# A third f32 product buffer in the first half of a four-layer graph network, placed in the unused message part of the node state

### Which function is being tuned?

```python
h = jnp.maximum(_layernorm(x, axis=-1), 0.0)
x = x + _L0_gnn_ref(h, adj, U, w_scale)

def _L0_gnn_ref(x, W, U, w_scale):
    Ws = 0.5 * (W + jnp.swapaxes(W, -1, -2))
    A = jax.nn.sigmoid(U @ U.T)
    K = Ws * A[None, :, :]
    deg = jnp.maximum(K.sum(axis=-1), EPS)
    d = jax.lax.rsqrt(deg)
    K = K * d[:, :, None] * d[:, None, :]
    return w_scale * jnp.einsum('bnm,bmc->bnc', K, x)
...
x = x + _L1_gnn_ref(...)   # attention over the graph
x = x + _L2_gnn_ref(...)   # message passing with a GRU
x = x + _L3_gnn_ref(...)   # normalized adjacency
```

### Which lines change?

The two product buffers in `scr` become three: the two as before, and as third the message channels of blocks 0 to 7 of `cat`, which nothing reads or writes in the first half. A product of 512 elements lies there as 8 pieces of 64, 130 elements apart. The buffers are taken in turn by the running number of the chunk over all graphs. The wait of `k_mul` for GpSimd is for the chunk three before. All three operations see each 128 columns as two pieces of 64.

```diff
-        k_f32_b = scr[:, 2048:3072].rearrange("p (s n) -> p s n", s=2)
+        k_f32_b = [scr[:, 2048 + 512 * s:2560 + 512 * s].rearrange("p (i c) -> p i c", c=C) for s in range(2)] \
+            + [cat[:, 0:8, 1:C + 1]]
...
-                act.activation(mat[:, n, m0:m1, 0, :],
-                               k_f32_b[:, ck % 2, 0:(m1 - m0) * P].rearrange("p (i c) -> p i c", c=P),
+                act.activation(mat[:, n, m0:m1, 0, :].rearrange("p i (t c) -> p i t c", t=2),
+                               k_f32_b[(b * NCH + ck) % 3][:, 0:2 * (m1 - m0), :].rearrange("p (i t) c -> p i t c", t=2),
                                ACT.Copy).then_inc(khi_done, 1)
...
                     pool.wait_ge(khi_done, b * NCH + (ck + 1))
-                    pool.tensor_tensor(mat[:, n, m0:m1, 1, :],
-                                       k_f32_b[:, ck % 2, 0:(m1 - m0) * P].rearrange("p (i c) -> p i c", c=P),
-                                       mat[:, n, m0:m1, 0, :], ALU.subtract).then_inc(klo_done, 1)
+                    pool.tensor_tensor(mat[:, n, m0:m1, 1, :].rearrange("p i (t c) -> p i t c", t=2),
+                                       k_f32_b[(b * NCH + ck) % 3][:, 0:2 * (m1 - m0), :].rearrange("p (i t) c -> p i t c", t=2),
+                                       mat[:, n, m0:m1, 0, :].rearrange("p i (t c) -> p i t c", t=2),
+                                       ALU.subtract).then_inc(klo_done, 1)
...
-                if not known(b, ck - 1):
-                    dve.wait_ge(klo_done, b * NCH + (ck - 1))
-
-                dve.scalar_tensor_tensor(out=k_f32_b[:, ck % 2, 0:w], in0=a_sum_b[:, ck % 2, 0:w],
-                                         scalar=0.5 * MAT_SCALE, in1=s_sig_b[:, ck % 2, 0:w], op0=ALU.mult,
+                if not known(b, ck - 2):
+                    dve.wait_ge(klo_done, b * NCH + (ck - 2))
+
+                dve.scalar_tensor_tensor(out=k_f32_b[(b * NCH + ck) % 3][:, 0:w // C, :],
+                                         in0=a_sum_b[:, ck % 2, 0:w].rearrange("p (i c) -> p i c", c=C),
+                                         scalar=0.5 * MAT_SCALE,
+                                         in1=s_sig_b[:, ck % 2, 0:w].rearrange("p (i c) -> p i c", c=C), op0=ALU.mult,
                                          op1=ALU.mult, accum_out=rsum[:, n, k:k + 1]).then_inc(kf_done, 1)
```

### Where does the old version spend its time?

How to read it: one execution, slowest core, us unless ns; L and a number is a source line. 1 busy time by engine, 2 the same in 40 slices (tenths; PEclk the granted TensorE clock), 3 DMA queues, 4 the chain that set the end, 5 groups by cost and what they waited for, 6 DMA issues and landing times. The chain is left out here.

```text
span 2546.0 us, 64968 instructions
## 1 busy us (share of the span) xinstructions
PE 2246.4 (88%) x26935; PEld 1794.3 (70%) x26935; DVE 1870.2 (73%) x4276; ACT 1452.5 (57%) x2842; POOL 474.3 (19%) x472
## 2 busy tenths in 40 slices
PE   4788888888887689999999989989999999999978
PEld 2466676666565577787787787787788778778758
DVE  5687687687685676886886887788688688688444
ACT  2876876866866472483474375267267258248204
POOL 2554554554552000000000000000000000000010
PEclk7888887897898889899899899899899999989986
DMA  5776776676775500440350260170071061052015
GB/s 153 214 222 179 212 222 180 211 221 178 213 218 168 174 2 18 141 142 2 126 174 1 89 211 2 48 252 2 34 232 35 26 214 62 18 180 79 2 73 145
DMA packets 210071, 323.03 MB, mean 127 GB/s; under 512 B 63346, under 2 KB 137202, under 8 KB 209778
## 3 DMA queue, kind: packets, MB, share of 16 engines
q1 hardware_dynamic: 209778, 318.88, 39.9%
HBM read 301.99 MB, written 16.84 MB: 125 GB/s over the span
## 5 line engine op out<-in xcount | busy, mean ns | idle before, releaser
L569 PE MATMUL acc<-vec,mat 128*128 128x130 f16 x4096 | 439.3, 225 | 30.7 <-DVE vec L1410 23.3
L1027 POOL TENSOR_TENSOR mat<-scr,mat 128x512 f16<-128x512 f32 (+3 forms) x320 | 358.8, 1124 | 377.2 <-ACT mat L799 377.0
L571 PE MATMUL acc<-vec,mat 128*128 128x65 f16 x4096 | 425.9, 196 | 0.0
L569 PEld LDWEIGHTS acc<-vec,mat 128*128 128x128 f16 x4096 | 381.0, 100 | 35.4 <-DVE vec L1410 24.7
L571 PEld LDWEIGHTS acc<-vec,mat 128*128 128x128 f16 x4096 | 372.7, 100 | 5.9
L637 PE MATMUL acc<-cat,scr 128*128 128x130 f16 x2048 | 354.7, 220 | 15.7 <-DVE scr L1337 15.7
L637 PE MATMUL acc<-vec,scr 128*128 128x130 f16 x2048 | 354.3, 220 | 0.0
L637 PE MATMUL acc<-vec_d,cols 128*128 128x130 f16 x2048 | 354.1, 219 | 0.0
L878 ACT ACTIVATE scr<-cols,s2st 128x512 bf16<-128x512 f32 x512 | 328.1, 714 | 5.8 <-PE acc L637 4.3
L837 ACT ACTIVATE mat<-tp 128x512 f16<-128x512 f32 x365 | 216.2, 597 | 159.7 <-PE tp L553 159.0
L1231 DVE SCALAR_TENSOR_TENSOR mat<-tp,mat 128x512 f16<-128x512 f32 x365 | 248.5, 689 | 64.3 <-ACT mat L837 46.0
(11 more groups left out here) (247 smaller groups left out, 4678.0 us busy)
## 6 DMA issues: line engine op xcount, KB each, us to landing
rows<-in_adj_dram SPq DMA_DIRECT2D x384, 512.0 KB, 4.8
cols<-in_adj_dram SPq DMA_DIRECT2D x96, 512.0 KB, 5.5
cols<-in_adj_dram SPq DMA_DIRECT2D x32, 384.0 KB, 4.8
rows<-in_adj_dram SPq DMA_DIRECT2D x32, 256.0 KB, 2.6
x_scratch<-xt SPq DMA_DIRECT2D x16, 512.0 KB, 4.1
v_scratch<-yred SPq DMA_DIRECT2D x8, 520.0 KB, 2.9
mat<-v_scratch SPq DMA_DIRECT2D x8, 520.0 KB, 5.5
cat<-in_x_dram SPq DMA_DIRECT2D x8, 512.0 KB, 4.3
```

What stands on the lines that cost most here:

```text
L569: pe.matmul(a[:, o:o + 2 * D], mat[:, j, i, 0, :], vec[:, j, :], start=(j == 0), stop=False, skip_group_check=True)
L571: ins = pe.matmul(a[:, o:o + D], mat[:, j, i, 1, :], vec[:, j, 0:D], start=False, stop=(j == NB - 1), skip_group_check=True)
L1027: pool.tensor_tensor(mat[:, n, m0:m1, 1, :], k_f32_b[:, ck % 2, 0:(m1 - m0) * P].rearrange("p (i c) -> p i c", c=P), mat[:, n, m0:m1, 0, : ...
```

### What were the times without the change?

| | |
|---|---|
| time, median of 3 runs | 2557.56 us (2553.94 to 2561.05) |
| the profiled execution's own time | 2547.89 us, span 2546.0 us |
| busy over the span | TensorE 88%, VectorE 73%, ScalarE 57%, GpSimd 19% |
| from 460 to 560 us, busy in 100 us | TensorE 87.14, VectorE 74.13, ScalarE 73.48, GpSimd 54.92; granted clock 0.85 |
| from 760 to 860 us, busy in 100 us | TensorE 76.65, VectorE 61.72, ScalarE 62.77, GpSimd 21.79; granted clock 0.90 |

### Faster or slower?

Change in run time: -1.3%.

The kernel with the third buffer takes 2523.60 us (median of 4 runs, 2519.09 to 2528.76), the kernel before 2555.75 us over 4 runs: ratio 0.9869, 95% interval 0.9851 to 0.9886. That is 32 us faster. The profiled execution spans 2517.3 us.

The account below looks back on a forecast made before the run. The prediction took TensorE, busy 87% of the first half and needing ScalarE's copies in order, as the limit. Of 28 us at most, about 10 us saved, up to 5 us given back: likeliest 2548 us, range 2530 to 2563 us.

Parts of the forecast that it names:

- the dense stretch brings nothing: First half, dense stretch: product done about 489.3 us, ScalarE took it at 490.45 us after the wide copy; buffer gains nothing.
- the count: First half, where GpSimd also adds the layer's result: about four times in seven graphs, 28 times 1 us, 28 us at most.
- the discount: TensorE, busy 87% of this part, needs ScalarE's copies in order: a third to a half counts as saved, about 10 us.
- The direction: Whole kernel: faster by over 0.3% chance 0.48, within 0.3% 0.34, slower by over 0.3% 0.18.
- the wait for GpSimd would go: VectorE at the product, 100 to 850 us: the third buffer removes most of the 66.9 us idle for GpSimd.
- much of it was hidden: First half: most of VectorE's 66.9 us wait for GpSimd to free the buffer is hidden.
- pieces of 64 elements in the node state cost nothing: VectorE's access in 64-element pieces costs the same: 686 ns against a best product of about 690.
- products would last longer: First half: earlier products overlap GpSimd's work more; mean already 847 ns where undisturbed ones take 690.
- The feared loss: First half: products and subtractions both last longer, low part 0.1 us later in most of 320 chunks: about 2580 us.
- Up to 5 us were given back: First half: if one product in ten is lengthened by 0.8 us where it matters, up to 5 us are lost again.

### Why was the prediction wrong?

**The main cause.** The kernel became 32 us faster (ratio 0.9869, interval 0.9851 to 0.9886) because the third product buffer took away idle time of ScalarE, which from chunk 14 of each graph on has no other: 32.7 us of idle time before its high parts in the trace of before, 2.7 us in the one of after, and a first half shorter by 29.8 us. With the third buffer kept and only the wait put back to the chunk two before, the kernel took 2556.84 us, the time of before (2556.74 us).

**Why two buffers made ScalarE wait.** VectorE's product and GpSimd's subtraction keep each other from running. A subtraction that began inside a product ended 1.70 to 1.72 us after the product's start in 98 of 99 cases, wherever it began, where an undisturbed subtraction took 1.16 us and a product 0.69 us. With two buffers the next product started 0.13 us after that, which fixed the pace at 1.84 us a chunk; and when another subtraction already stood in GpSimd's queue, it started before the product and the product took 1.5 to 1.6 us. ScalarE needs 2.0 us for a chunk with its widest copy (high parts at 370.43, 372.43 and 374.42 us), and there the pace is hidden, but 1.35 to 1.57 us where the copies are half or a quarter as wide, and there it ran dry. The high parts of the kernel before, with the copies between them:

```profile
378.19 0.74 ACT L799 ACTIVATE mat<-scr 128x512 f16<-128x512 f32 x1
...
379.19 0.72 ACT L807 ACTIVATE mat<-acc 128x512 f16<-128x512 f16 x1
...
379.76 0.76 ACT L799 ACTIVATE mat<-scr 128x512 f16<-128x512 f32 x1
...
380.75 0.53 ACT L807 ACTIVATE mat<-acc 128x256 f16<-128x256 f16 x1
...
381.11 0.78 ACT L799 ACTIVATE mat<-scr 128x512 f16<-128x512 f32 x1
...
383.22 0.63 ACT L799 ACTIVATE mat<-scr 128x512 f16<-128x512 f32 x1 [0.85 <-DVE scr L1156]
```

They stand 1.57 and 1.35 us apart, and the next one has to wait 0.85 us for its product. With the third buffer VectorE gets ahead during the wide copies and the lead covers the narrow ones. The test: with the subtraction halved in seven graphs the two-buffer kernel took 2509.56 us and the three-buffer kernel 2505.06 us, so the third buffer's 32 us shrank to 4.5 us.

The Trainium skill, SBUF — State Buffer, section Who interferes with whom, says that a VectorE instruction with two SBUF inputs contends with a GpSimd instruction that reads SBUF; it calls the pair of ports that the two share an exclusive lock, and says that the order of issue decides who blocks. The trace agrees: a subtraction that came second ended at the common 1.71 us, and a product that came second was stretched to 1.5 to 1.6 us. VectorE's sum, which has one of its inputs in PSUM, lasted 0.68 to 0.69 us whether GpSimd ran or not.

**The step that failed: the dense stretch brings nothing.** The prediction took a product that was done at 489.3 us and whose high part ScalarE began only at 490.45 us, after a wide copy, and concluded that the buffer brings nothing in the dense stretch. That is right at this chunk. It was then taken for all chunks but those with the adding of the layer's result, so their term in the sum was nothing, and they held the larger part of the gain. Graph 0 has no adding beside it, and from chunk 14 on ScalarE lost 2.93 us in it before and 0.23 us after. With the adding narrowed to 1 of 64 channels in seven graphs the two-buffer kernel took 2540.66 us and the three-buffer kernel 2515.25 us: 25 us of difference by the medians, 18 us by the spans of the profiled executions, with little adding left to collide with. In graphs 1 to 7 ScalarE's losses of the kernel before lie at chunks 17 to 19 and at 30 and 31, while the adding stands at chunks 4, 10, 18 and 28.

**The second step that failed: the count and the discount.** The prediction counted 28 collisions of 1 us with the adding and kept only a third to a half of them, about 10 us, because TensorE was busy 87% of this part. The 10 us is near what the adding was worth, 7 us by the medians (32 us with it, 25 us without most of it) and 11 us by the spans, but by luck, since two errors cancel. The count was too high: the adding at chunks 4 and 10 lies before chunk 14, where the buffer changed next to nothing, and graphs 1 to 7 lost 4.25 us each from chunk 14 on where graph 0, without any adding, lost 2.93 us, so the adding, together with all else that graph 0 lacks, made up 1.3 us a graph and not 4. The discount was wrong as well: none of ScalarE's loss was hidden, for 30.0 us less of it made the first half 29.8 us shorter. TensorE's share is an average, and it says nothing of which engine the chunks wait for; ScalarE's zero idle time outside these waits does. The size could have been read before the run from ScalarE's idle time from chunk 14 on, 32.7 us. Over all chunks ScalarE's waits for products are longer (120.0 us), but they fell by 27.8 us, nearly the time saved. In other runs the two moved together too: with two buffers and the halved subtraction the waits were 75.2 us and the kernel 47 us faster; with the wait put back 119.1 us, and no gain. With ScalarE's high part ahead of its wide copies they stayed at 121.8 us, and the 9 us lost there went with TensorE's waits for the copies.

**What was right.** The direction; that the wait for GpSimd would go (66.9 to 2.1 us); that much of it was hidden, though a little over half (66.9 us of waits, 32 us of gain) and not nearly all; that pieces of 64 elements in the node state cost nothing; and that products would last longer, 847 to 880 and 902 ns. The feared loss from that did not come: subtractions did not last longer (1288 ns before, 1285 and 1286 ns after), and VectorE had time to spare (busy 81% from 460 to 560 us of the kernel after), so that a product could wait inside its instruction where it had waited for the buffer. Up to 5 us were given back for it in the prediction: one product in ten of 320, 0.8 us longer, would be 25.6 us, the rest of the way to 5 us was not worked out, and the 2548 us, which are 2557.56 less 10, leave them out.

**The clock as another cause.** TensorE's granted clock rose with the change: its mean from the start to the last product is 0.85 before and 0.90 after. The traces settle what this did from chunk 14 on. These are the stretches from the high part of chunk 14 to that of chunk 39, two graphs of the kernel before (busy time of PE, PEld, DVE, ACT and POOL with their counts, then the granted clock and the DMA's share and rate):

```profile
257.84:307.87 50.03, 44.30 (x449) 31.56 (x447) 34.39 (x78) 45.80 (x103) 33.32 (x30) 0.83 0.78 242
...
737.23:787.26 50.03, 40.71 (x444) 28.87 (x442) 33.98 (x76) 45.80 (x103) 33.29 (x30) 0.91 0.63 196
```

And two of the kernel after:

```profile
160.80:206.85 46.05, 40.69 (x448) 29.39 (x445) 36.92 (x78) 45.61 (x103) 33.01 (x30) 0.89 0.84 256
...
711.73:758.42 46.69, 41.80 (x444) 30.40 (x442) 36.13 (x76) 45.90 (x103) 32.88 (x30) 0.83 0.68 213
```

At 0.83 and at 0.91 the kernel before needed the same 50.03 us (its graphs 1 to 7 took 50.03 to 50.22 us); at 0.89 and at 0.83 the kernel after needed 46.05 and 46.69 us. ScalarE was busy 45.6 to 45.9 us in all four, and what changed is its idle time. So at an equal clock of 0.83 the stretch is 3.3 us shorter, while the kernel before did not differ at all between 0.83 and 0.91 and the kernel after by 0.64 us between 0.83 and 0.89. The second half took as long as before (1762.3 and 1763.4 us). No run held the clock fixed, so a small part of the 32 us could still come from it. Its rise can be a consequence of the shorter stretches as well as a cause; that is not shown.

### What carries over to other kernels?

When one engine has no idle time but one wait, that wait can be worth its full length, as it was here (30.0 us of idle time, 29.8 us of gain), whatever the busy share of another engine is; look for it before discounting. A ring of two buffers that joins two engines which block each other gives a fixed pace (1.84 us a chunk here). Such a pace can be hidden where the next engine needs more (2.0 us) and is still lost wherever that need dips (1.35 to 1.57 us); a third buffer pays in those dips. Where one chunk is judged hidden, judge also the chunk of the pattern that the next engine handles fastest.

### What did the runs show of the hardware?

VectorE's multiplication with both inputs in SBUF (128x512, f32) and GpSimd's subtraction kept each other from running: with the subtraction second, both were over 1.71 us after the product's start, with 0.69 and 1.16 us for each alone; with the product second, it lasted 1.5 to 1.6 us. The profile shows this as a longer instruction and not as idle time or a wait. From the end of a subtraction to the start of the product that waited for it passed 0.13 us, and a subtraction already in GpSimd's queue got ahead of the product. Halving GpSimd's work also shortened VectorE's own instructions where the product hardly waited for a buffer (0.77 us a graph): before chunk 14 a graph took 3.9 us less, while VectorE computed the layer norm.
